# Routed feed-forward stages with another order of weight copies, another split of the expansion's features, and values by way of DRAM in one attention stage

**Trace summary.** The page is one execution under the profiler, slowest core; times in us unless marked ns, Lnnn a source line. Parts: engine busy times, 40 slices in busy tenths (PEclk is TensorE's granted clock), DMA queues, the critical chain, the costliest instruction groups (busy, mean ns, idle before and its releaser), DMA issues. The chain is left out here.

```text
span 850.9 us, 17292 instructions
## 1 busy us (share of the span) xinstructions
PE 782.4 (92%) x6291; PEld 529.9 (62%) x6292; DVE 450.2 (53%) x918; ACT 367.6 (43%) x790; POOL 180.4 (21%) x191
## 2 busy tenths in 40 slices
PE   6999889899998889999989879998999899998997
PEld 4666567677775534444448556765579577765564
DVE  5667577877753623334349676774011466744231
ACT  2376543554442033333425575443332355432553
POOL 0461113635500134444200002000000020001242
PEclk9999999999988999999999999999999999998999
DMA  9031100000003977411134001666000026502111
GB/s 317 6 42 22 22 2 2 1 1 2 1 2 86 256 187 189 106 37 37 29 94 107 2 1 17 147 139 148 0 1 2 0 41 153 135 2 97 44 45 36
DMA packets 79249, 54.29 MB, mean 64 GB/s; under 512 B 52967, under 2 KB 72713, under 8 KB 79181
## 3 DMA queue, kind: packets, MB, share of 16 engines
q1 hardware_dynamic: 71644, 41.26, 20.4%
q0 software_dynamic: 3520, 7.87, 3.3%
q10 hardware_dynamic: 4016, 4.23, 1.5%
HBM read 44.88 MB, written 8.46 MB: 63 GB/s over the span
## 5 line engine op out<-in xcount | busy, mean ns | idle before, releaser
L80 PE MATMUL banks<-con 128*128 128x512 f32 (+1 forms) x230 | 99.7, 547 | 2.9 <-DVEq L2292 1.4
L1989 PE MATMUL banks<-moe_wu,moe_xf 96*64 x200 | 69.5, 492 | 11.8 <-issue 8.3
L1992 PE MATMUL banks<-x,moe_xf 96*64 96x384 f32 x200 | 69.6, 492 | 0.0
L80 PEld LDWEIGHTS banks<-con 128*128 128x128 f32 x230 | 41.9, 197 | 30.2 <-issue 26.9
L155 ACT ACTIVATE ln_sq<-x 96x544 f32<-96x544 f32 x32 | 20.9, 655 | 85.7 <-DVE x L147 85.6
L1989 PEld LDWEIGHTS banks<-moe_wu,moe_xf 96*64 96x64 f32 x200 | 25.4, 136 | 46.2 <-issue 46.2
L2315 DVE TENSOR_TENSOR moe_hid<-banks,moe_gs 128x384 f32<-128x384 f32 x25 | 13.9, 558 | 71.5 <-PE banks L1992 68.6
L689 PE MATMUL banks<-x,a_wqkv 96*96 96x272 f32 x192 | 48.0, 395 | 0.0
L2164 POOL DMA_INDIRECT moe_xs<-moe_x_rows,moe_taken x25 | 29.2, 1169 | 78.0 <-PE banks L1972 56.6
L1217 DVE TENSOR_TENSOR a_kx<-a_k,con 96x1632 f32<-96x1632 f32 x21 | 38.7, 1850 | 7.9 <-ACT a_k L994 7.7
L165 PE MATMUL banks<-ln_sq,con 96*96 96x272 f32 x128 | 35.9, 403 | 4.0 <-ACT ln_sq L155 3.9
(11 more groups left out here) (426 smaller groups left out, 1880.5 us busy)
## 6 DMA issues: line engine op xcount, KB each, us to landing
moe_wu<-in_moe_up SPq DMA_DIRECT2D x16, 576.0 KB, 5.0
f_w<-in_f_e SPq DMA_DIRECT2D x10, 576.0 KB, 9.0
moe_wd<-in_moe_down SPq DMA_DIRECT2D x16, 288.0 KB, 5.7
patch_px<-in_patches SPq DMA_DIRECT2D x4, 768.0 KB, 11.5
a_vt<-a_v_rows SPq DMA_DIRECT2D x72, 36.0 KB
a_v_rows<-a_vtok SPq DMA_DIRECT2D x24, 96.0 KB, 2.0
f_wu<-in_f_up SPq DMA_DIRECT2D x4, 576.0 KB
f_wd<-in_f_down SPq DMA_DIRECT2D x4, 576.0 KB
```

Of the source, the lines that this page charges most:

```text
L80: self.nc.tensor.matmul(self.ps[bank][:, 0:width], self.ident, self.con[:, 0:width], start=True, stop=True)
L1989: nc.tensor.matmul(ps[2 + 2 * p + u][0:HT, 0:BW], xf[0:KU[a], p, a, 0:HT], wu[0:KU[a], bass.ds(e, 1), a, u * BW:(u + 1) * BW].rearrange("p ...
L1992: last = nc.tensor.matmul(ps[2 + 2 * p + u][HT:RT, 0:BW], xf[0:KU[a], p, a, HT:RT], up_copy[p][0:KU[a], a, u * BW:(u + 1) * BW], start=a = ...
```

**Old kernel.**

| what | before |
|---|---|
| median of 3 runs (851.40 to 861.41) | 855.83 us |
| the profiled execution | 852.73 us |
| its span | 850.9 us |
| mean granted TensorE clock | 0.986 |
| TensorE busy | 782.4 us, 92% |
| VectorE busy | 450.2 us, 53% |
| ScalarE busy | 367.6 us, 43% |
| GpSimd busy | 180.4 us, 21% |

**Reference program.**

```python
# wide attention: q, k turned by rope; causal softmax; k, v repeated 4 times over the heads
out = jnp.einsum('bhqk,bhkd->bhqd', attn, v)
# top-2 of 16 experts, 192 -> 2 x 384 -> 192
for e in range(16):
    gu = x2d @ w_gate_up[e]
    gate, up = jnp.split(gu, 2, axis=-1)
    h = jax.nn.silu(gate) * up
    out = out + combine[:, e:e + 1] * (h @ w_down[e])
# top-1 of 4 experts, 192 -> 768 -> 192
h = gelu(x @ W1[n] + b1[n]);  y = h @ W2[n] + b2[n]
```

**Patch.** In the routed stages VectorE copies the weights of the tile after next before it multiplies gate and up of the next tile. TensorE reads the expert numbers at the head of a tile's turn, and issues the expansion at its end; the order of the products themselves stays. Two experts' loads are in flight where there was one. In the top-2 stage the 192 features are contracted as 128 and 64: the expansion's weights lie in SBUF as 768 columns of the first 128 features on 128 partitions and 384 columns in which the last 64 features of gate (partitions 0 to 63) and of up (64 to 127) lie above one another. The last 64 features of the rows are turned twice, to partitions 0 to 63 and to 64 to 127, so that four products of 64 features by 64 rows (gate and up, two halves of the tile) use four quarters of TensorE. VectorE also copies the first half's weights of the last 64 features.

In the wide attention the values are computed with tokens on partitions, written to DRAM, and read back in the layout in which they are weighed, both for a chunk of 16 images; the transposes of the values on TensorE and their copies on ScalarE fall away. The early router products of the last chunk are divided among the weighing steps.

```diff
 # experts' weights
-        self.wu = self.sb("wu", [rows, self.E, 2, up.shape[3]])
+        self.wu = self.sb("wu", [rows, self.E, *up.shape[2:]])
...
-    a["moe_up"] = np.ascontiguousarray(g["L0_ffn_w_gate_up"].reshape(NE, 2, HD, 2 * EF).transpose(0, 2, 1, 3))
+    w = g["L0_ffn_w_gate_up"]
+    a["moe_up"] = np.ascontiguousarray(np.concatenate([w[:, 0:128], np.concatenate([w[:, 128:, 0:EF], w[:, 128:, EF:]], 1)], 2))
 # wide attention: values
-        vs = sb("vs", [WD, 2, IC, KVH, SLOT])
-        vt = sb("vt", [KS, 2, GI, WD])
+        vtok = sb("vtok", [128, 2, 2 * D + HD])
+        vt = sb("vt", [KS, 2, IC, WD])
+        v_rows = nc.dram_tensor(name + "_v_rows", (NC, CW + 1, D), F32).ap()
...
+            for c in range(NC):
+                write_values(c)
+                read_values(c)
...
+                    for u in range(2):
+                        for a in range(2):
+                            nc.tensor.matmul(to[:, u * D:(u + 1) * D], chunk(x2, c)[:, a, 128 * u:128 * (u + 1)], wv[:, a], start=a == 0, stop=a == 1)
+                    for a in range(2):
+                        for m in range(2):
+                            last = nc.tensor.matmul(to[SLOT * m:SLOT * (m + 1), 2 * D:2 * D + HD], chunk(x2, c)[:, a, CW - SLOT:CW],
+                                                    wv[:, a, m * HD:(m + 1) * HD], start=a == 0, stop=a == 1)
...
-            def turn_values(g):
...
-                for i in range(GI):
-                    last = nc.tensor.transpose(to[0:KS, i * WD:(i + 1) * WD],
-                                               vs[:, c % 2, (g % GPC) * GI + i].rearrange("p g k -> p (g k)"), env.ident[0:WD, 0:WD])
...
+                    if u == 4 and g % GPC == 0:
+                        pe.wait_ge(v_in[c % 2], 16 * KVH * (c // 2 + 1))
...
+                    elif u < ROUTED:
+                        env.route_early(pe, router, x2, 0, u, u + 1)
 # routed stages, SyncE
-            for e in range(FIRST, E):
-                experts.load(sp, range(e, e + 1))
-                sp.wait_ge(w_in[e], experts.loaded)
-                sp.sem_inc(w_ready, 1)
+            for e in range(FIRST, E + 1):
+                if e < E:
+                    experts.load(sp, range(e, e + 1))
+                if e > FIRST:
+                    sp.wait_ge(w_in[e - 1], experts.loaded)
+                    sp.sem_inc(w_ready, 1)
 # routed stages, TensorE
             def turn_x(i, p):
...
+                if top2:
+                    nc.tensor.transpose(ps[0][:, 0:RT], xs[:, p, 0:128], env.ident)
+                    nc.tensor.transpose(ps[0][0:REST, RT:2 * RT], xs[:, p, 128:D], env.ident)
+                    last = nc.tensor.matmul(ps[0][REST:, RT:2 * RT], xs[:, p, 128:D], env.ident, start=True, stop=True)
...
+            def up(i, p, e):
                 pe.wait_ge(x_moved, i + 1)
                 pe.wait_ge(up_copied, i + 1)
...
+                if top2:
+                    wait(pe, hid_ready, i - 1)
+                    for u in range(2):
+                        to, cut = ps[2 + 2 * p + u], slice(u * BW, (u + 1) * BW)
+                        nc.tensor.matmul(to[0:HT, 0:BW], xf[:, p, 0, 0:HT], wu[:, bass.ds(e, 1), cut].rearrange("p e f -> p (e f)"),
+                                         start=True, stop=False)
+                        nc.tensor.matmul(to[HT:RT, 0:BW], xf[:, p, 0, HT:RT], up_copy[p][:, cut], start=True, stop=False)
+                    for u in range(2):
+                        to, rest = ps[2 + 2 * p + u], slice(u * REST, (u + 1) * REST)
+                        nc.tensor.matmul(to[0:HT, 0:BW], xf[rest, p, 1, 0:HT], low_copy[p][rest], start=False, stop=True)
+                        nc.tensor.matmul(to[HT:RT, 0:BW], xf[rest, p, 1, HT:RT], up_copy[p][rest, FN2:], start=False, stop=True).then_inc(up_ready, 1)
...
-            up(0, 0)
+            up(0, 0, expert(0, True))
+            up(1, 1, expert(1, True))
             def body(i, p, ahead):
-                if ahead >= 1:
-                    up(i + 1, 1 - p)
+                later = not isinstance(i, int) or i >= 1
+                e_down = expert(i - 1) if later else None
+                e_up = expert(i + 2, True) if ahead >= 2 else None
                 turn_hidden(i, p)
                 if ahead >= 2:
                     turn_x(i + 2, p)
-                if not isinstance(i, int) or i >= 1:
-                    down(i - 1, 1 - p)
+                if later:
+                    down(i - 1, 1 - p, e_down)
+                if ahead >= 2:
+                    up(i + 2, p, e_up)
 # routed stages, VectorE
             def copy_up(i, p):
+                first = expert(i, 0) if top2 else None
                 e = expert(i, 1)
                 dve.wait_ge(w_ready, e + 1)
                 wait(dve, up_ready, i * 2 - 2)
...
+                if top2:
+                    V.tensor_copy(low_copy[p], wu[:, bass.ds(first, 1), FN2:].rearrange("p e f -> p (e f)"))
+                    V.tensor_copy(up_copy[p], wu[:, bass.ds(e, 1)].rearrange("p e f -> p (e f)")).then_inc(up_copied, 1)
...
             def body(i, p, ahead):
+                if ahead >= 2:
+                    copy_up(i + 2, p)
                 if top2 and ahead >= 1:
                     gate(i + 1, 1 - p)
-                if ahead >= 2:
-                    copy_up(i + 2, p)
                 if not isinstance(i, int) or i >= 1:
                     move_y(i - 1, 1 - p)
```

More of the change, by code:

```diff
@@ L300, in allocate @@
         self.E, rows = up.shape[0], up.shape[1]
-        self.rows, self.loaded = rows, 48 if rows > HD else 32
-        self.wu = self.sb("wu", [rows, self.E, 2, up.shape[3]])
+        self.rows, self.loaded = rows, 48 if HD < rows < 128 else 32
+        self.wu = self.sb("wu", [rows, self.E, *up.shape[2:]])
         self.wd = self.sb("wd", [128, self.E, down.shape[1] // 128, D])
@@ L310, in load @@
         for e in some or range(self.E):
-            sp.dma_start(self.wu[0:HD, e], self.dram["up"][e, 0:HD]).then_inc(self.w_in[e], 16)
-            if self.rows > HD:
+            whole = HD if self.rows < 128 else 128
+            sp.dma_start(self.wu[0:whole, e], self.dram["up"][e, 0:whole]).then_inc(self.w_in[e], 16)
+            if self.rows > whole:
                 sp.dma_start(self.wu[HD:, e], self.dram["up"][e, HD:]).then_inc(self.w_in[e], 16)
@@ L1412, in stage_wide_attention @@
     TQK = JQ + KVH
-    NT = TQK + 2
+    NT = TQK + 1
     RB = 4
+    ROUTED = 2 * CW // 128
     with ExitStack() as ctx:
@@ L1446, in stage_wide_attention, with fill_of @@
         filled, moved, out_ready, h_added = (sem(n) for n in ("filled", "moved", "out_ready", "h_added"))
[L1447 to L1453, removed]
+        v_padded, v_written, v_in = sem("v_padded"), sem("v_written"), [sem("v0_in"), sem("v1_in")]
+        def fill_of(g, u):
+            return 6 * g + u
         block = ctx.enter_context(nc.Block())
@@ L1458, in _, with write_values, read_values @@
         def _(sp):
+            def write_values(c):
+                sp.wait_ge(taken, NT * (c + 1))
+                for u in range(2):
+                    sp.dma_start(v_rows[c, 128 * u:128 * (u + 1)], vtok[:, c % 2, u * D:(u + 1) * D]).then_inc(v_written, 16)
+                for m in range(2):
+                    sp.dma_start(v_rows[c, 256:CW, m * HD:(m + 1) * HD],
+                                 vtok[SLOT * (m + 1) - (CW - 256):SLOT * (m + 1), c % 2, 2 * D:2 * D + HD]).then_inc(v_written, 16)
+            def read_values(c):
+                sp.wait_ge(v_written, 64 * (c + 1))
+                if c >= 2:
+                    sp.wait_ge(filled, fill_of(GPC * (c - 1) - 1, 5) + 1)
+                for g in range(KVH):
+                    sp.dma_start(vt[SLOT * g:SLOT * g + N + 1, c % 2],
+                                 bass.AP(v_rows.tensor, c * (CW + 1) * D + g * WD, [[D, N + 1], [N * D, IC], [1, WD]])).then_inc(v_in[c % 2], 16)
+            sp.wait_ge(zeroed, 1)
+            sp.dma_start(v_rows[:, CW:CW + 1].rearrange("c t d -> t c d"), vt[0:1, 0, 0:NC * KVH].rearrange("p (c g) d -> p c (g d)", c=NC)).then_inc(v_padded, 16)
+            sp.wait_ge(v_padded, 16)
+            for c in range(NC):
+                write_values(c)
+                read_values(c)
             for w in ahead:
@@ L1474, in project @@
                     pe.wait_ge(added, 2 * (c - 2) + t + 1)
+                to = ps[2 + t % 2]
                 if t < TQK:
-                    w, at, rows = (wq, 128 * t, 128) if t < JQ else (wk, 128 * (t - JQ), 128)
-                else:
[L1478 to L1481, removed]
+                    w, at = (wq, 128 * t) if t < JQ else (wk, 128 * (t - JQ))
+                    for a in range(2):
+                        last = nc.tensor.matmul(to[:, 0:CW], w[:, a, at:at + 128], chunk(x2, c)[:, a], start=a == 0, stop=a == 1)
+                else:
+                    for u in range(2):
+                        for a in range(2):
```

(105 more changed lines are left out.)

**After the run.** Change in run time: -2.9%.

The changed kernel takes 830.60 us in the median of four runs (828.82 to 832.40), the one before on the same chip 854.40 us (851.40 to 861.41). The ratio is 0.971, with a 95% interval of 0.964 to 0.978: faster by about 3%, 24 us. Medians and ratios here leave out an execution that is over 1.5% longer than the fastest of its kernel; there was one such in all, and it is named where it stands.

What follows compares the result with a forecast made beforehand. With the ring broken, TensorE's own work bounds the top-2 tiles at 3.95 us. Tiles 26 us, less 1 for the ends, plus 4 from attention make 29: 855.8 - 29 = 827, with filled gaps 825 us, between 812 and 839.

Steps and rivals of the forecast that it cites:

- this ring: Top-2 tiles: expansion, gate product, copy, next expansion set the 5.04 us period, not TensorE's work; copying first breaks it.
- the copy run during the expansion ahead: Top-2 tiles: with copying first, VectorE's copy for a tile runs during the expansion ahead of it.
- TensorE's own work: Top-2 tiles, after copying first: TensorE's work bounds, sum 3.9 us per tile, taken as 3.95.
- six slots: Top-2 expansion: four slots of 128 features and two more, 6 x 0.32 = 1.9 us against 2.73.
- the rest as before: Top-2 tile after the expansion products, from 320.87 to about 322.6: stays 1.75 us.
- the third turn of the rows: Top-2 tiles: turning the rows a third time adds about 0.2 us.
- the 1.05: Top-2 saving per tile in us: 25 tiles give 26 us, a few less for the first and last.
- The four small products: Top-2 expansion: four 64x64 products at once; if one after another, 5.9 us per tile and 873 us; slower 0.03.
- The second load in flight: Top-2 stage: adds little, since no wait there ends on a load.
- The top-1 stage: Top-1 stage: products follow without a gap, so nothing is gained there.
- filled gaps: Forecast total: 827 us without them, 825 us with them.
- The term of the transposes: Wide attention: 64 value transposes leave TensorE, 2 x 2.4 = 4.8 us, of which about 4 us remain.

**Why the time fell, and what of the prediction held.**

**The main cause.** The kernel became faster because VectorE copies the weights of a later tile before it waits for the expansion that it must multiply. Before, expansion, gate product, copy and next expansion stood in a ring, and a tile took 5.04 us although TensorE had 4.4 us of work. With that one swap made alone in the kernel before, the time fell from 857.67 to 842.67 us on the same chip, a tile took 4.41 us and TensorE had no gap. With all of the change but that swap, the kernel took 873.11 us, slower than before it, and a tile 6.05 us. The prediction named this ring as what sets the period, and that held. It had the copy run during the expansion ahead; it starts at that expansion's end in nearly every tile, and is still done 0.5 to 1.0 us before the next one starts.

**The split of the features.** The prediction had TensorE's own work at 3.95 us per tile after the split: six slots of 0.32 us for the expansion, the rest as before, and 0.2 us for the third turn of the rows. It is 4.18 us. (From the 5.04 us before to 3.95 it is 1.09 us and not the 1.05 that it multiplied by 25; that is 1 us in all.) The four small products do run at once, as said, and the third turn costs 0.27 us, as a lag of one half of the tile behind the other (without it a tile took 3.91 us). The mis-sized term is the six slots: without the lag they take 2.19 us and not 1.93, since each change of the products' form costs 0.11 us, from 128 by 64 to 64 by 64 and again to the full transposes, and the two sets of four stand 0.37 us apart and not 0.32. Part of this was to be seen before: eight slots of 0.32 us, 2.56, took 2.73 us up to the transposes, and the prediction set bare slots against that stretch. At each change it is 0.43 us from one start to the next, against 0.32 between products of one form. The Trainium skill names a mechanism for this in "TensorEngine Tiling (Array Packing)", Tiling Modes: changing the mode, not just the tile, drains the engine. The trace agrees with that, but no run tested it apart. So the split gives 0.23 us per tile, 4.41 to 4.18, and the tiles got 20.6 us shorter where the prediction counted 25.

**Without the swap the rest would have lost.** The prediction did not look at the parts apart. In the old order the new form makes the ring longer: gate and up now end together, at the end of the expansion, so SiLU starts after it and not under its second half, and 0.75 us pass between the expansion's end and the gate product where it was 0.04; and two expert numbers are read and two copies made where there was one of each, with 1.20 us of idle time ahead of them where it was 0.47. The expansion itself got only 0.50 us shorter. With all of the change but the swap the ring was 6.05 us against 5.04, and the tiles took 147.2 us against 126.6 before the change and 106.0 after it. The gains do not add: the swap alone gives 14.9 us in the tiles, the rest of the change alone costs 20.6, both together give 20.6.

**The second load in flight.** The prediction said that it adds little. With one load in flight the changed kernel took 830.16 us, and its tiles 105.9 us against 106.0.

**The top-1 stage.** The prediction said that nothing happens there, since its products follow one another without a gap. Its tiles took 58.5 us before and 58.3 after. The 2.8 us that its routing lost in the profiled execution lie in the idle products ahead of the first tile, which ran at a granted clock of 0.64 after and 1.00 before. The kernel with nothing but the swap shows 0.63 in that place as well, so it does not hang on the split or on the attention; whether the kernel before shows it in other executions stays open.

**The wide attention.** The prediction gave 4 us for the 64 transposes of the values that leave TensorE, and 2 for filled gaps. The stage became 8.0 us shorter in the profiled execution. The term of the transposes was over-sized: with the whole old attention put back the stage was 8.1 us longer than the changed kernel's, and with only the router products put back in one lump it was 6.6 us longer, so that by subtraction 1.5 us remain for the transposes. What the prediction did not see is that from this lump on TensorE ran at half clock, 1.2 GHz, for 10 to 14 us, through the last weighing and into the output projection: 0.60 in the mean of 8 us before, 0.59 and 0.50 in two kernels with the old attention, 0.50 with only the lump put back, 1.00 in all without it. How much of the 6.6 us is the clock and how much the gaps was not taken apart. In the medians the old attention costs 5.0 us (835.15 against 830.16), less than in the traces. That the stage came out near the forecast 6 us is luck: the transposes gave less than forecast, and the clock was not among its terms.

**The sum.** 825 us was forecast and 830.6 measured. The tiles gave 20.6 us and not 25; the attention gave 5 to 8 us where 6 were forecast, for another reason in the main; the two routings took 1.6 and 2.8 us back in the profiled execution. On one chip the steps were 857.67 us before, 842.67 with the swap alone, 835.15 with all but the attention, and 830.16 with all but the second load: of 27.5 us, 15.0 are the swap's.

**What to carry to other kernels.**

When an engine with half its time free stands on the critical path, look for a ring: start at the wait that recurs in each turn, follow it through the engines until it comes back, and ask which of its steps needs nothing from the others. That step belongs ahead of the wait, not behind it. Shorten the work of the engine that waits only after the ring is open, and look at what the shorter form adds to the ring: here, with the ring still closed, it made the tiles 20.6 us longer.

A wait put down to "issue" can still have an owner. Here, in 20 of the 23 waits of the top-2 tiles before the change, the next product started 0.19 to 0.24 us after another engine's copy had ended, and that constant distance told more than the label.

**What the runs showed of the hardware that was not expected.**

- In a lump of 24 products of 16 columns in 3.6 us, with TensorE busy all the time by the profile, the granted clock fell to half, and it stayed there for 13.6 us though larger products stood behind the lump. The same products set in groups of four among the steps of the weighing left the clock at 1.00. The Trainium skill, in "TensorE: Matmul & The Clock Gate", Part 1, has these two levels, 1.2 and 2.4 GHz, and says that the engine's clock depends on how busy it has been of late. Taken by the profile's busy time in the lump, 3.60 of 3.60 us, that would have kept the clock up here; the granted clock of these rows decides, and it fell.
- Reading two expert numbers into registers between two instructions of VectorE stands beside 1.20 us of idle time when nothing hides it; one read stood beside 0.47 us. Which part is the read and which the address that is worked out from it was not taken apart.
